# Attention plus low-rank FFN on one core: another order for the statistics of block 2, the first P tiles and the last P pairs

## The chip, the cores and the metric

The kernel runs on one core of one Trainium2 chip. The metric is the device time of one execution in microseconds (us). The core has five instruction queues that run on their own and meet only at semaphores: PE (matmul), DVE (vector), ACT (scalar), POOL (GpSimd) and SP, which here only issues DMAs. Each queue runs its instructions strictly in the order in which they are written, so an instruction that waits holds up all that is behind it on its engine.

## What is computed

For each of 8 blocks of 1024 rows and 256 columns (fp32):

```
xn  = layernorm(x)
q, k, v = xn @ wq.T + bq,  xn @ wk.T + bk,  xn @ wv.T + bv
a   = softmax(q @ k.T / 16) @ v
out = x + a + xn @ (W + up_aux @ lora_up @ lora_down @ down_aux).T + b
```

## The kernel before, in words

The scores are not made from q and k: the product of the two weight matrices is made once (`a_hi`, `a_lo`), then z = A xn once a block, and the scores are z times xn. An fp32 product is made of three matmuls on two parts, hi and lo: ACT copies a value rounded (the hi part), DVE or POOL subtracts to get the lo part, and PE does hi by hi, hi by lo, lo by hi (L968 to L970; L1059 to L1061 for P times V).

A block b is worked in two chunks c of 512 queries; g = 2b + c counts the 16 chunks, and LAST is 15. For each chunk the steps are:

- `scores(g, n)`, n = 0 to 7, on PE: 6 matmuls each, into 6 banks of PSUM. Tiles 0 to 3 go to `s_ps`, 4 and 5 to the two banks `g_ps`, 6 and 7 to `s_ps` 0 and 1 again.
- `make_tile_max(g, n)` on DVE (L793, L797): a running maximum over the eight tiles. `make_raw` on ACT (L627) copies tiles 0 and 1 out of their banks, so that tiles 6 and 7 can use them.
- `make_block_max`, `make_top` on DVE (L802 to L822): the maximum over partitions.
- `shift(g, i)` on DVE (L832), six of them, in the order of tiles 4, 5, 6, 7, 2, 3, and `shift_raw(g)` on POOL (L501) for tiles 0 and 1: scores minus the maximum, from PSUM to `s` in SBUF. They free the banks.
- `make_p` on ACT (L636): the exponential, in place. `make_p_hi(g, j)` on ACT (L643) rounds a pair of tiles, j = 0 to 3, and `make_p_lo` on POOL (L493) makes the lo part.
- `p_times_v(g, u)`, u = 0 to 3, on PE: 24 matmuls each, and `make_out` on DVE (L848, L850).

Beside these run the *groups* of the next block, four transposes and four z products (k = 0 to 3 and 4 to 7; blocks 0 and 1 only for the transposes) and eight products with the value and FFN weights (k = 8 to 15). `group(b, k)` is PE's part, `make_group_hi` ACT's (L576, L579, L583) and `make_group_lo` DVE's (L755, L760, L765 and L769). They use the two banks `g_ps` (block 0's k = 8 to 15: `o_ps`).

From block 2 (EARLY) on, x comes transposed from memory and is normed by POOL. The statistics go this way: `make_stats` and `make_mean_var` on DVE (L742, L748), `make_rstd` on POOL (L421 to L430), `make_stat_cols` on ACT (L609, 16 small copies), `make_stat_rows` on DVE (L781), `norm_x_t` on POOL (L479). The statistics of block b are also needed for the row constants e, which ACT makes from POOL's product (`make_prod`, L446 or L455; `make_e_sum`, L593; `make_e`, L600).

PE's loop at L1127 does, for g = 0 to 14: scores(g+1, 0) and (g+1, 1), two groups (place 0), scores(g+1, 2) to (g+1, 7), then p_times_v(g, 0) to (g, 3) with two groups behind each but the first (places 1 to 3). The waits that matter here are in `scores` (L1015):

```
n < 4    : wait shifted         (shift(g-1, n+2) has freed bank n)
n = 4, 5 : wait group_done      (both make_group_lo of place 0 have freed g_ps)
n = 6, 7 : wait raw_made, tile_max_made
```

In the last chunk the pairs of P go to buffers that block 6 has left (`p_pair`, L297). ACT makes all four p_hi up to LAST except pairs 2 and 3 of LAST, POOL makes the lo part of pair 0 of LAST, and DVE the rest (`make_last_p`, L834).

Of the kernel before, what the change touches and what calls it, by code (L numbers as in the profile page):

```python
# [5 lines left out]
def attention_plus_lora_ffn(  # L6
# [34 lines left out]
    B, S, D = x.shape  # L41
    PT = 128
    BANK = 512
    TILES = S // PT
# [38 lines left out]
    with ctx:  # L83
# [309 lines left out]
        def _(pool):  # L393
# [127 lines left out]
            for b in range(B):  # L521

                make_p_lo(CHUNKS * b)
                if b == 0:
                    make_rstd(EARLY, 0)
                shift_raw(CHUNKS * b + 1)
                if b + 1 == B:

                    make_p_lo(LAST, 1)
                    break  # L530
# [22 lines left out]
        def _(act):  # L553
# [131 lines left out]
            make_p(0, 4)  # L685
            make_p(0, 5)

            make_groups_hi(0, 0, 0)
            make_raw(1, 0)
            make_p_hi(0, 2)  # L690
            make_p(0, 6)
            make_p(0, 7)
            make_p_hi(0, 3)
            make_raw(1, 1)

            for g in range(LAST):
                b, c = divmod(g, CHUNKS)
                later = c == 1 and b + 2 < B
                if g > 0:
                    make_p_hi(g, 0)  # L700
                    make_raw(g + 1, 0)
                    make_p_hi(g, 1)
                    make_groups_hi(b, c, 0)
                    make_raw(g + 1, 1)
                    make_p_hi(g, 2)
                    make_p_hi(g, 3)
                if c == 0 and b + 2 < B:
                    make_stat_cols(b + 2)
# [18 lines left out]
                if c == 0 and b + 1 < B:  # L727
                    make_e_sum(b + 1, range(TILES))
                    make_e(b + 1)

        @block.vector
        def _(dve):
# [101 lines left out]
            def make_last_p(j):  # L834
                if j == 1:

                    dve.wait_ge(p_hi_made, PAIRS * LAST + 2)
                else:
                    dve.wait_ge(p_made, TILES * LAST + 2 * j + 2)
                    nc.vector.tensor_copy(p_pair(LAST, p_hi_sb, j), s_pair(j)).then_inc(last_p_hi_made, 1)  # L840
                    dve.wait_ge(last_p_hi_made, j - 1)
                nc.vector.tensor_tensor(p_pair(LAST, p_lo_sb, j), s_pair(j), p_pair(LAST, p_hi_sb, j).bitcast(f32),
                                        ALU.subtract).then_inc(last_p_lo_made, 1)
# [55 lines left out]
            dve.wait_ge(x_loaded[0], DMA)  # L899
            make_stats(EARLY, range(1))  # L900
            make_tile_max(0, 4)
            make_stats(EARLY, range(1, 2))
            make_tile_max(0, 5)
            make_stats(EARLY, range(2, 4))
            make_group_lo(0, 2 * NT + 2)
            make_stats(EARLY, range(4, 5))
            make_group_lo(0, 2 * NT + 3)
            make_stats(EARLY, range(5, 6))
# [6 lines left out]
            for i in range(3):  # L915
                shift(0, i)
            make_group_lo(0, 2 * NT + 6)
            shift(0, 3)
            shift(0, 4)
            make_group_lo(0, 2 * NT + 7)  # L920
            shift(0, 5)
            make_stats(EARLY, range(6, TILES))
            make_mean_var(EARLY)
            nc.vector.tensor_reduce(e_row_sum[:, :], e_row, AXIS, ALU.add).then_inc(e_row_sum_made, 1)

            for g in range(LAST):
# [7 lines left out]
                if b + 2 < B and c == 1:  # L934
                    make_stat_rows(b + 2)
                for n in range(2, TILES):
                    make_tile_max(g + 1, n)
                make_block_max(g + 1)
                make_top(g + 1)
                if g + 1 == LAST:  # L940
                    make_out(b, c * QT)
                shift(g + 1, 0)
                shift(g + 1, 1)
                if g + 1 < LAST:
                    make_out(b, c * QT)
# [3 lines left out]
                make_groups_lo(b, c, 1)  # L949
                if c == 1 and b + 3 < B:  # L950
# [6 lines left out]
                if g + 1 == LAST:  # L957
                    for j in range(1, PAIRS):
                        make_last_p(j)
# [5 lines left out]
        def _(pe):  # L965
# [73 lines left out]
            def p_times_v(g, u):  # L1039
# [10 lines left out]
                for j in range(PAIRS):  # L1050
                    if u == 0 and g == LAST and j > 0:
                        pe.wait_ge(last_p_lo_made, j)
# [118 lines left out]
```

## Time and profile before

| | us |
|---|---|
| median of 3 runs (lowest, highest) | 531.82 (531.72, 531.98) |
| the profiled execution | 531.98 |
| its span, first to last instruction | 530.2 |
| PE busy | 513.7 (97%) |
| DVE, ACT, POOL busy | 367.7, 276.1, 372.3 |

The profiled execution is the slowest of the three. Between its time and its span lie 1.8 us outside the trace. A matmul's end is modelled, so PE's state is better read from the starts of neighbouring matmuls than from its busy time. In a timeline row the brackets give the idle time of the engine before the instruction and what ended it.

### The profile page before, as it was taken

The numbers are of one execution on the slowest core, as the hardware profiler recorded it, in microseconds if no ns is written. First come the engines' busy times: TensorE is split into PE (matmuls) and PEld (weight loads), VectorE is DVE, ScalarE is ACT, GpSimd is POOL, SyncE is SP. The second block draws the span as 40 slices with busy tenths as digits, with TensorE's granted clock in tenths as the row PEclk, the third lists the DMA queues.
The fourth block names the chain that finished last, engine by engine and source line by source line (L and its number), as shares of the span: only waits on it lengthen the run. The fifth ranks groups of instructions, "written<-read, shape, count | busy, mean of one in ns | idle before, by whom it ended". The sixth has DMA issues, their size and how long they took to land.

```text
span 530.2 us, 8097 instructions
## 1 busy us (share of the span) xinstructions
PE 513.7 (97%) x2948; PEld 447.7 (84%) x2948; DVE 367.7 (69%) x839; ACT 276.1 (52%) x589; POOL 372.3 (70%) x221
## 2 busy tenths in 40 slices
PE   5998999999999999999999999999999999999997
PEld 4676797888978888888988889898988889888887
DVE  4778875976669674895839767596757748385692
ACT  2744677165663647357381565736574463724350
POOL 2832784986979866998669978698678976660730
PEclk9999999999999999999999999999999999999999
DMA  8020005000050001300040100501012010000002
GB/s 246 25 80 1 1 2 198 2 40 2 1 198 2 40 1 63 137 2 40 1 175 25 41 2 0 199 1 41 0 37 85 1 41 1 40 1 20 22 1 79
DMA packets 8694, 25.04 MB, mean 47 GB/s; under 512 B 1850, under 2 KB 3792, under 8 KB 7760
## 3 DMA queue, kind: packets, MB, share of 16 engines
q1 hardware_dynamic: 7328, 24.38, 12.9%
q8 instruction: 23, 0.38, 0.3%
q10 hardware_dynamic: 1328, 0.16, 0.2%
q14 instruction: 15, 0.12, 0.1%
HBM read 16.15 MB, written 8.39 MB: 46 GB/s over the span
## 4 chain that ended last, share of the span: by engine, by line
PE 84%; DVE 9%; ACT 4%; issue 1%; DMA 1%; POOL 0%; ACTq 0%; DVEq 0%; POOLq 0%
PE g_ps L968 11%; PE g_ps L970 10%; PE g_ps L969 10%; PE o_ps L1059 10%; PE o_ps L1061 10%; PE o_ps L1060 10%; PE s_ps L968 7%; PE s_ps L969 7%; PE s_ps L970 7%; DVE tile_max L797 1%; ACT prod L593 1%; ACT s L636 1%; DVE s L832 1%; DMA bk_col<-in_L_attn_bk 1%; ACT p_hi L643 1%
## 5 line engine op out<-in xcount | busy, mean ns | idle before, releaser
L493 POOL TENSOR_TENSOR p_lo<-s,p_hi 128x1024 fp32r<-128x1024 f32 x60 | 142.7, 2409 | 41.7 <-ACT p_hi L643 41.7
L636 ACT ACTIVATE s<-s,e 128x512 f32<-128x512 f32 x128 | 84.4, 714 | 127.1 <-DVE s L832 127.1
L1059 PE MATMUL o_ps<-v_hi,p_hi 128*128 128x258 f32 x480 | 136.1, 284 | 0.7 <-DVE base L850 0.7
L1061 PE MATMUL o_ps<-v_hi,p_lo 128*128 128x258 f32 x480 | 135.6, 282 | 0.0
L1060 PE MATMUL o_ps<-v_lo,p_hi 128*128 128x256 f32 x480 | 135.0, 281 | 0.0
L1060 PEld LDWEIGHTS o_ps<-v_lo,p_hi 128*128 128x128 f32 x480 | 91.1, 190 | 1.8
L1059 PEld LDWEIGHTS o_ps<-v_hi,p_hi 128*128 128x128 f32 x480 | 90.3, 188 | 2.7 <-DVE base L850 0.9
L1061 PEld LDWEIGHTS o_ps<-v_hi,p_lo 128*128 128x128 f32 x480 | 90.6, 189 | 0.0
L797 DVE SCALAR_TENSOR_TENSOR tile_max<-s_ps,e,tile_max 128x512 f32<-128x512 f32 x80 | 59.7, 746 | 27.6 <-PE s_ps L970 24.6
L501 POOL TENSOR_TENSOR s<-raw,tile_max 128x1024 f32<-128x1024 f32 x16 | 38.4, 2399 | 53.9 <-DVE tile_max L822 50.2
L968 PE MATMUL s_ps<-xt_hi,zt_hi 128*128 128x512 f32 x192 | 75.3, 392 | 0.1
L970 PE MATMUL s_ps<-xt_hi,zt_lo 128*128 128x512 f32 x192 | 74.8, 390 | 0.0
L969 PE MATMUL s_ps<-xt_lo,zt_hi 128*128 128x512 f32 x192 | 74.8, 390 | 0.0
L643 ACT ACTIVATE p_hi<-s 128x1024 fp32r<-128x1024 f32 x60 | 61.9, 1059 | 0.1
L479 POOL TENSOR_TENSOR x_t<-x_t,prod 128x1024 f32<-128x1024 f32 x24 | 57.7, 2403 | 0.9
L968 PE MATMUL g_ps<-vf_hi,xt_hi 128*128 128x512 f32 x112 | 44.7, 399 | 0.9 <-DVE s L832 0.5
L970 PE MATMUL g_ps<-vf_hi,xt_lo 128*128 128x512 f32 x112 | 44.3, 396 | 0.0
L969 PE MATMUL g_ps<-vf_lo,xt_hi 128*128 128x512 f32 x112 | 44.2, 395 | 0.0
L968 PEld LDWEIGHTS s_ps<-xt_hi,zt_hi 128*128 128x128 f32 x192 | 36.0, 188 | 8.3 <-DVE s L832 0.6
L970 PEld LDWEIGHTS s_ps<-xt_hi,zt_lo 128*128 128x128 f32 x192 | 36.0, 188 | 7.9
L583 ACT ACTIVATE v_hi<-g_ps 128x256 fp32r<-128x256 f32 x56 | 20.8, 385 | 42.0 <-PE g_ps L970 42.0
L969 PEld LDWEIGHTS s_ps<-xt_lo,zt_hi 128*128 128x128 f32 x192 | 36.1, 188 | 7.4
(143 smaller groups left out, 991.0 us busy)
## 6 DMA issues: line engine op xcount, KB each, us to landing
out<-base SPq DMA_DIRECT2D x15, 512.0 KB, 2.7
x_sb<-in_L_attn_x SPq DMA_DIRECT2D x7, 1024.0 KB, 8.0
x_t<-in_x_t SPq DMA_DIRECT2D x6, 1024.0 KB, 6.0
x_sb<-in_L_attn_x SPq DMA_DIRECT2D x4, 256.0 KB, 6.3
out<-base SPq DMA_DIRECT2D x4, 128.0 KB, 1.9
s<-in_L_attn_wk SPq DMA_DIRECT2D x1, 256.0 KB, 3.1
s<-in_L_attn_wq SPq DMA_DIRECT2D x1, 256.0 KB, 5.8
s<-in_L_attn_wv SPq DMA_DIRECT2D x1, 256.0 KB, 7.0
```

Source lines behind the costliest of these rows:

```text
L479: nc.gpsimd.tensor_tensor(x_t[:, :, half(h)], x_t[:, :, half(h)], stat_rows[:, row, half(h)].unsqueeze(1).to_broadcast([PT, DT, S // 2]), ...
L493: nc.gpsimd.tensor_tensor(p_pair(g, p_lo_sb, j), s_pair(j), p_pair(g, p_hi_sb, j).bitcast(f32), ALU.subtract).then_inc(p_lo_made, 1)
L501: nc.gpsimd.tensor_tensor(s[:, 0:RAW, :], raw[:, :, :], top[:, :].unsqueeze(1).to_broadcast([PT, RAW, Q]), ALU.subtract)\
L636: nc.scalar.activation(s[:, n, :], s[:, n, :], ACT.Exp, bias=e[b % 2][:, n:n + 1]).then_inc(p_made, 1)
L643: nc.scalar.activation(p_pair(g, p_hi_sb, j), s_pair(j), ACT.Copy).then_inc(p_hi_made, 1)
L797: nc.vector.scalar_tensor_tensor(tile_max[:, :], score_bank(n)[:, :], e[b % 2][:, n:n + 1], tile_max[:, :], ALU.add, ALU.max).then_inc(til ...
L968: nc.tensor.matmul(ps, left_hi(d), right_hi(d), start=(d == 0), stop=False)
L969: nc.tensor.matmul(ps, left_hi(d), right_lo(d), start=False, stop=False)
L970: mm = nc.tensor.matmul(ps, left_lo(d), right_hi(d), start=False, stop=(d == DT - 1))
L1059: nc.tensor.matmul(o[:, 0:D + ONES], hi, v_hi[i][:, n, :], start=first, stop=False)
L1060: nc.tensor.matmul(o[:, 0:D], hi, v_lo[i][:, n, :], start=False, stop=False)
L1061: mm = nc.tensor.matmul(o[:, 0:D + ONES], lo, v_hi[i][:, n, :], start=False, stop=last)
```

## The change

`shift_raw(1)` goes ahead of `make_rstd(2)` on POOL, and POOL makes the lo part of pairs 0 and 1 of the last chunk instead of pair 0 alone. On ACT, p_hi of pairs 2 and 3 of chunk 0 go ahead of the first two copies of transposes of block 1 (`make_groups_hi(0, 0, 0)`) and of `make_raw(1, 0)`. `make_stat_cols(2)` goes from the head of turn g = 0 to its end, behind `make_e(1)`. On DVE, the eight `make_stats` of block 2 leave chunk 0 and go between the tile maxima of chunk 1 (the last three behind the last of these); `make_mean_var(2)` goes behind the transposes' second pair. Four lo parts and six shifts of chunk 0 get another order: shift 0, shift 1, group 14, shift 2, shift 3, group 15, shift 4, shift 5. In turn g = 14, `make_out(7, 0)` goes behind the first two shifts, and DVE makes the P pairs 2 and 3 of the last chunk, no longer the lo part of pair 1.

```
--- before.py
+++ after.py
@@ -521,12 +521,12 @@
             for b in range(B):
 
                 make_p_lo(CHUNKS * b)
+                shift_raw(CHUNKS * b + 1)
                 if b == 0:
                     make_rstd(EARLY, 0)
-                shift_raw(CHUNKS * b + 1)
                 if b + 1 == B:
 
-                    make_p_lo(LAST, 1)
+                    make_p_lo(LAST, PAIRS // 2)
                     break
                 if b + 1 < EARLY:
                     make_prod(b + 1)
@@ -682,29 +682,25 @@
             make_group_hi(0, 2 * NT + 7)
             make_p(0, 3)
             make_p_hi(0, 1)
-            make_p(0, 4)
-            make_p(0, 5)
-
-            make_groups_hi(0, 0, 0)
-            make_raw(1, 0)
-            make_p_hi(0, 2)
-            make_p(0, 6)
-            make_p(0, 7)
-            make_p_hi(0, 3)
-            make_raw(1, 1)
+            for j in range(2, PAIRS):
+                make_p(0, 2 * j)
+                make_p(0, 2 * j + 1)
+                make_p_hi(0, j)
 
             for g in range(LAST):
                 b, c = divmod(g, CHUNKS)
                 later = c == 1 and b + 2 < B
                 if g > 0:
                     make_p_hi(g, 0)
-                    make_raw(g + 1, 0)
+                make_raw(g + 1, 0)
+                if g > 0:
                     make_p_hi(g, 1)
-                    make_groups_hi(b, c, 0)
-                    make_raw(g + 1, 1)
+                make_groups_hi(b, c, 0)
+                make_raw(g + 1, 1)
+                if g > 0:
                     make_p_hi(g, 2)
                     make_p_hi(g, 3)
-                if c == 0 and b + 2 < B:
+                if c == 0 and 0 < b < B - 2:
                     make_stat_cols(b + 2)
                 make_p(g + 1, 0)
                 make_p(g + 1, 1)
@@ -727,6 +723,8 @@
                 if c == 0 and b + 1 < B:
                     make_e_sum(b + 1, range(TILES))
                     make_e(b + 1)
+                    if b == 0:
+                        make_stat_cols(EARLY)
 
         @block.vector
         def _(dve):
@@ -832,13 +830,11 @@
                 nc.vector.tensor_tensor(s[:, n, :], score_bank(n)[:, :], top[:, :], ALU.subtract).then_inc(shifted, 1)
 
             def make_last_p(j):
-                if j == 1:
-
-                    dve.wait_ge(p_hi_made, PAIRS * LAST + 2)
-                else:
-                    dve.wait_ge(p_made, TILES * LAST + 2 * j + 2)
-                    nc.vector.tensor_copy(p_pair(LAST, p_hi_sb, j), s_pair(j)).then_inc(last_p_hi_made, 1)
-                    dve.wait_ge(last_p_hi_made, j - 1)
+                dve.wait_ge(p_made, TILES * LAST + 2 * j + 2)
+                if j == PAIRS // 2:
+                    dve.wait_ge(pv_mm, TILES * (B - 1))
+                nc.vector.tensor_copy(p_pair(LAST, p_hi_sb, j), s_pair(j)).then_inc(last_p_hi_made, 1)
+                dve.wait_ge(last_p_hi_made, j - 1)
                 nc.vector.tensor_tensor(p_pair(LAST, p_lo_sb, j), s_pair(j), p_pair(LAST, p_hi_sb, j).bitcast(f32),
                                         ALU.subtract).then_inc(last_p_lo_made, 1)
 
@@ -896,31 +892,24 @@
             make_tile_max(0, 3)
             make_group_lo(0, 2 * NT)
             make_group_lo(0, 2 * NT + 1)
-            dve.wait_ge(x_loaded[0], DMA)
-            make_stats(EARLY, range(1))
             make_tile_max(0, 4)
-            make_stats(EARLY, range(1, 2))
             make_tile_max(0, 5)
-            make_stats(EARLY, range(2, 4))
             make_group_lo(0, 2 * NT + 2)
-            make_stats(EARLY, range(4, 5))
             make_group_lo(0, 2 * NT + 3)
-            make_stats(EARLY, range(5, 6))
             make_tile_max(0, 6)
             make_tile_max(0, 7)
             make_block_max(0)
             make_group_lo(0, 2 * NT + 4)
             make_top(0)
             make_group_lo(0, 2 * NT + 5)
-            for i in range(3):
-                shift(0, i)
+            shift(0, 0)
+            shift(0, 1)
             make_group_lo(0, 2 * NT + 6)
+            shift(0, 2)
             shift(0, 3)
+            make_group_lo(0, 2 * NT + 7)
             shift(0, 4)
-            make_group_lo(0, 2 * NT + 7)
             shift(0, 5)
-            make_stats(EARLY, range(6, TILES))
-            make_mean_var(EARLY)
             nc.vector.tensor_reduce(e_row_sum[:, :], e_row, AXIS, ALU.add).then_inc(e_row_sum_made, 1)
 
             for g in range(LAST):
@@ -933,20 +922,23 @@
                 make_groups_lo(b, c, 0)
                 if b + 2 < B and c == 1:
                     make_stat_rows(b + 2)
+                if g == 0:
+                    dve.wait_ge(x_loaded[0], DMA)
                 for n in range(2, TILES):
                     make_tile_max(g + 1, n)
+                    if g == 0:
+                        make_stats(EARLY, range(n - 2, n - 1 if n < TILES - 1 else TILES))
                 make_block_max(g + 1)
                 make_top(g + 1)
-                if g + 1 == LAST:
-                    make_out(b, c * QT)
                 shift(g + 1, 0)
                 shift(g + 1, 1)
-                if g + 1 < LAST:
-                    make_out(b, c * QT)
+                make_out(b, c * QT)
                 for i in range(2, HELD):
                     shift(g + 1, i)
                 make_out(b, c * QT + 1)
                 make_groups_lo(b, c, 1)
+                if c == 0 and b == 0:
+                    make_mean_var(EARLY)
                 if c == 1 and b + 3 < B:
                     dve.wait_ge(x_loaded[(b + 3) % 2], DMA * ((b + 4) // 2))
                     make_stats(b + 3, range(TILES // 2))
@@ -955,8 +947,8 @@
                     make_stats(b + 3, range(TILES // 2, TILES))
                     make_mean_var(b + 3)
                 if g + 1 == LAST:
-                    for j in range(1, PAIRS):
-                        make_last_p(j)
+                    make_last_p(2)
+                    make_last_p(3)
                 make_groups_lo(b, c, 2)
             for t in range(TILES - QT - 1, TILES):
                 make_out(B - 1, t)
@@ -1048,8 +1040,8 @@
                 q = slice(u * PT, (u + 1) * PT)
                 o = o_ps[u % 2]
                 for j in range(PAIRS):
-                    if u == 0 and g == LAST and j > 0:
-                        pe.wait_ge(last_p_lo_made, j)
+                    if u == 0 and g == LAST and j >= PAIRS // 2:
+                        pe.wait_ge(last_p_lo_made, j - 1)
                     elif u == 0:
                         pe.wait_ge(p_lo_made, PAIRS * g + j + 1)
                     for m in range(2):
```

## Rows read from the trace of the kernel before

**Rows 1.** Part 1 of the page: busy time, share of the span, instructions.
```profile
PE 513.7 (97%) x2948; PEld 447.7 (84%) x2948; DVE 367.7 (69%) x839; ACT 276.1 (52%) x589; POOL 372.3 (70%) x221
```

**Rows 2.** Waits of PE over the whole run: total us, times, longest.
```profile
PE g_ps L968 <- DVE xt_lo L755: 2.0, 3, 1.1
...
PE o_ps L1059 <- DVE v_hi L842: 0.9, 1, 0.9
```

**Rows 3.** Timeline of PE, 45 to 62 us: start, us, instruction.
```profile
50.17 0.50 PE L968 MATMUL s_ps<-xt_hi,zt_hi 128*128 128x512 f32 x1
...
56.59 0.39 PE L969 MATMUL s_ps<-xt_lo,zt_hi 128*128 128x512 f32 x1
56.82 0.39 PE L970 MATMUL s_ps<-xt_hi,zt_lo 128*128 128x512 f32 x1
58.33 0.50 PE L968 MATMUL g_ps<-xt_hi,zt_hi 128*128 128x512 f32 x1 [1.12 <-DVE xt_lo L755]
```

**Rows 4.** Timeline of DVE, 30 to 112 us.
```profile
48.25 1.27 DVE L832 TENSOR_TENSOR s<-g_ps,tile_max 128x512 f32<-128x512 f32 x2
...
50.04 0.41 DVE L765 TENSOR_TENSOR v_lo<-o_ps,v_hi 128x256 fp32r<-128x256 f32 x1
...
53.84 0.74 DVE L742 BATCH_NORM_STATS2 stats<-x_sb 128x6 f32<-128x256 f32 x2
...
56.99 1.28 DVE L755 TENSOR_TENSOR xt_lo<-g_ps,xt_hi 128x512 fp32r<-128x512 f32 x2
...
64.10 0.75 DVE L797 SCALAR_TENSOR_TENSOR tile_max<-s_ps,e,tile_max 128x512 f32<-128x512 f32 x1 [0.61 <-PE s_ps L970]
64.89 0.71 DVE L802 STREAM_TRANSPOSE tile_max_t<-tile_max 128x512 f32<-128x512 f32 x1
```

**Rows 5.** Timeline of ACT, 30 to 112 us.
```profile
49.59 0.36 ACT L583 ACTIVATE v_hi<-o_ps 128x256 fp32r<-128x256 f32 x1
...
55.38 1.06 ACT L576 ACTIVATE xt_hi<-g_ps 128x512 fp32r<-128x512 f32 x2
56.33 0.59 ACT L627 ACTIVATE raw<-s_ps 128x512 f32<-128x512 f32 x1
56.81 1.06 ACT L643 ACTIVATE p_hi<-s 128x1024 fp32r<-128x1024 f32 x1
...
60.10 0.58 ACT L627 ACTIVATE raw<-s_ps 128x512 f32<-128x512 f32 x1
64.67 4.01 ACT L609 ACTIVATE stat_cols<-norm_stats 32x16 f32<-32x16 f32 x16 [4.00 <-POOL norm_stats L426]
```

**Rows 6.** Chain that ended last, 80 to 92 us: start, us, what.
```profile
83.50 3.20 ACT prod L593 x16
```

**Rows 7.** Timeline of PE, 88 to 92.2 us.
```profile
91.31 0.47 PE L968 MATMUL g_ps<-xt_hi,zt_hi 128*128 128x512 f32 x1 [0.26 <-DVE base L769]
```

**Rows 8.** Timeline of POOL, 30 to 112 us.
```profile
62.66 0.22 POOL L421 TENSOR_TENSOR var_eps<-mean_var,eps_all 128x8 f32<-128x8 f32 x1
...
70.97 5.05 POOL L446 TENSOR_TENSOR prod<-x_t,e_row 128x512 f32<-128x512 f32 x4
75.97 4.63 POOL L437 TENSOR_TENSOR base<-x_sb,bias_all 128x2048 f32<-128x2048 f32 x1
```

**Rows 9.** Timeline of DVE, 445 to 531 us.
```profile
512.41 1.23 DVE L842 TENSOR_TENSOR v_lo<-s,xt_hi 128x1024 fp32r<-128x1024 f32 x1 [0.65 <-ACT xt_hi L643]
```

**Rows 10.** Busy time by stretch; granted clock follows POOL.
```profile
527.00:529.00 2.00, 0.09 (x1) 0.00 (x0) 0.65 (x2) 0.00 (x0) 0.00 (x0) 1.00 0.15 52
529.00:530.20 1.20, 0.00 (x0) 0.00 (x0) 0.00 (x0) 0.00 (x0) 0.00 (x0) 0.50 0.07 23
```

**Rows 11.** Timeline of PE, 5 to 20 us.
```profile
10.92 0.55 PE L968 MATMUL s_ps<-p_hi 128*128 128x256 f32 x1
...
13.19 0.41 PE L969 MATMUL s_ps<-p_hi 128*128 128x256 f32 x1
13.40 0.41 PE L970 MATMUL s_ps<-p_hi 128*128 128x256 f32 x1
```

More of the change, by code:

```diff
@@ L684, in _ @@
             make_p_hi(0, 1)
[L685 to L694, printed above, removed]
+            for j in range(2, PAIRS):
+                make_p(0, 2 * j)
+                make_p(0, 2 * j + 1)
+                make_p_hi(0, j)
             for g in range(LAST):
@@ L729, in _ @@
                     make_e(b + 1)
+                    if b == 0:
+                        make_stat_cols(EARLY)
         @block.vector
@@ L914, in _ @@
             make_group_lo(0, 2 * NT + 5)
-            for i in range(3):
-                shift(0, i)
+            shift(0, 0)
+            shift(0, 1)
             make_group_lo(0, 2 * NT + 6)
+            shift(0, 2)
             shift(0, 3)
+            make_group_lo(0, 2 * NT + 7)
             shift(0, 4)
-            make_group_lo(0, 2 * NT + 7)
             shift(0, 5)
-            make_stats(EARLY, range(6, TILES))
-            make_mean_var(EARLY)
             nc.vector.tensor_reduce(e_row_sum[:, :], e_row, AXIS, ALU.add).then_inc(e_row_sum_made, 1)
@@ L935, in _ @@
                     make_stat_rows(b + 2)
+                if g == 0:
+                    dve.wait_ge(x_loaded[0], DMA)
                 for n in range(2, TILES):
                     make_tile_max(g + 1, n)
+                    if g == 0:
+                        make_stats(EARLY, range(n - 2, n - 1 if n < TILES - 1 else TILES))
                 make_block_max(g + 1)
                 make_top(g + 1)
-                if g + 1 == LAST:
-                    make_out(b, c * QT)
                 shift(g + 1, 0)
                 shift(g + 1, 1)
-                if g + 1 < LAST:
-                    make_out(b, c * QT)
+                make_out(b, c * QT)
                 for i in range(2, HELD):
@@ L949, in _ @@
                 make_groups_lo(b, c, 1)
+                if c == 0 and b == 0:
+                    make_mean_var(EARLY)
                 if c == 1 and b + 3 < B:
@@ L957, in _ @@
                 if g + 1 == LAST:
-                    for j in range(1, PAIRS):
-                        make_last_p(j)
+                    make_last_p(2)
+                    make_last_p(3)
                 make_groups_lo(b, c, 2)
```

35 lines of the change are left out of this document (15 added, 20 removed).

## The prediction, made before the changed kernel ran

> **What bounds the kernel now.** I began with the page's busy times. PE is busy for 513.7 of 530.2 us [rows 1], and each queue is in order, so the change can gain only where PE stands still, and loses wherever it makes PE stand still anew. Next I took PE's waits: the three for a lo part of the transposes come to 2.0 us and the one for the last P pairs to 0.9 [rows 2]. The timelines then show where they lie. PE issues the last matmul of scores(1, 3) at 56.82; one issue slot is 0.23 (56.59 to 56.82), so it could go on at 57.05, but scores(1, 4) starts at 58.33 [rows 3]. It waits until both lo parts of the transposes of block 1 have freed the two g_ps banks: DVE makes them from 56.99 to 58.27 [rows 4], when ACT has copied the hi parts from 55.38 to 56.44 [rows 5]. A second such place is scores(2, 4) at 91.31 [rows 7]: there the chain of waits runs through ACT, whose e sums of block 1 begin at 83.50 [rows 6], and which goes on without a break to the value groups that free g_ps. So of all that the change moves, what counts is what stands on ACT and DVE ahead of these two frees, and ahead of the maximum of a chunk.
>
> **The change part by part**, against the profiled execution, 531.98 us. Its sum is carried as the delay of PE.
>
> *Shifts and lo parts of chunk 0.* scores(1, 0) waits for shift 2. Before: shifts 0, 1, 2, then group 14's lo part at 50.04 [rows 4], and PE starts at 50.17 [rows 3]. Now group 14 stands ahead of shift 2, and its v_hi is ready only at 49.59 + 0.36 = 49.95 [rows 5]. Shifts 0 and 1 take 48.25 to 49.46 [rows 4], DVE idles to 49.98, the two operations of the group take 0.66, the shift 0.6: 51.25, so scores(1, 0) starts at 51.3, 1.15 later. The transposes come behind it, and scores(1, 3) now issues its last at about 57.6, still ahead of what follows. Cost by itself: nothing, as the next wait is longer.
>
> *ACT order of chunk 0.* Before, ACT did the two transposes' hi parts at 55.38, raw at 56.33, then p_hi 2, p 6, p 7, p_hi 3 from 56.81 to 60.10 [rows 5], 3.29 us. Now these 3.29 come first, then raw (56.33 to 56.81, 0.48), then the hi parts: they begin at 55.38 + 3.29 + 0.48 = 59.15, with about 0.1 for the new joints 59.25. The first ends 0.6 later, at 59.85; DVE's pair of lo parts takes 1.28 [rows 4] and ends at 61.15; PE goes on at 61.2 instead of 58.33 [rows 3]. **Plus 2.9 us.** Nothing hides it: PE is in order, and behind scores(1, 4) stands all that PE has. The bounds are 2.4 (ACT without joints, DVE's second lo part right behind ACT) and 3.8 (all of ACT's 3.77 passed on). p_hi 2 and 3 come 1.4 us earlier, and so POOL's lo parts, but p_times_v(0, 0) did not wait for them.
>
> *Statistics of block 2.* The five single ones and the pair filled idle time of DVE, and their going gains nothing there. The last pair and make_mean_var stood at 53.84 to 55.2 [rows 4] ahead of tile_max(1, 0), and go too; that gain is lost, as DVE now waits for ACT's hi parts. In chunk 1, one of them behind each of tile maxima 2 to 6 is hidden: a maximum (0.67 between neighbours) and 0.35 are less than the 1.37 that PE takes for a tile. The last three stand behind tile_max(1, 7) and ahead of the transpose of the maximum. Before, these two are 0.79 apart, 64.10 and 64.89 [rows 4], of which 0.12 is the wait for the result; now 0.67 + 3 x 0.33 = 1.66. Every shift of chunk 1, the out in between and the lo part that z group (1, 4) waits for follow, and PE waited for that already. **Plus 0.9 us** (bounds 0.3, if p_times_v(0, 0) and (0, 1) absorb part, and 1.2). make_mean_var, 0.6 us, delays out(0, 2), for which nobody waits soon.
>
> *POOL.* make_rstd(2) waits for mean_var now at about 78.9 (74.5 before for the lo part ahead of it, plus 3.8, plus 0.6), with prod(1) and x_bias(1) behind it. It takes 2.3 (its first step begins at 62.66 [rows 8], ACT has the result at 64.67 [rows 5], one small step follows). prod takes 5.05 and x_bias 4.63 [rows 8]: prod ends at 86.3, x_bias at 90.9. ACT wants the first pair of prod at 83.50 + 3.8 = 87.3 [rows 6] and the last 2.4 later: hidden by 3 us. x_bias is wanted by DVE at 90.1 + 3.8 or later: hidden. If POOL were 3 us slower still, e would be late by the rest. SP: the load of x_t for block 2 waits for prod(1), the load of block 3 for x_bias(1); they go 1.4 and about 5 us later than the rest moves, with more than 8 us to spare each.
>
> *stat_cols(2).* Its 16 copies take 4.01 us [rows 5]. At 64.67 they lay in time in which ACT waited for POOL and then for shifts. Now they stand behind make_e(1), in the unbroken ACT chain to scores(2, 4): e sums, e, **stat_cols**, p_hi, raw, p_hi, two v_hi, then four DVE operations, then PE at 91.31 [rows 6, 7]. Nothing in this chain waits for anything else, so they move PE in full: **plus 3.95 us** (bounds 3.4, if DVE and PE catch up a little, and 4.1). PE's idle time there, 0.26 [rows 7], becomes some 4.2.
>
> *The tail.* DVE used to make three lo parts and two copies between 512.41 and 517.45, and PE waited 0.9 for the last [rows 2, 9]. Now it makes two and two: at 1.23 [rows 9] for a lo part and 0.65 for a copy some 3.8 us, begun when p 5 is there, about 513.1. p comes 0.5 earlier, as two shifts stand ahead of out(7, 0). The last lo part is ready at 516.95, 0.5 sooner. out(7, 0) itself is 1.35 later; that holds p_times_v(14, 2) for 0.8, but (14, 3) waited anyway and moves by 0.15. POOL's lo part of pair 1 comes at 514.4, and PE asks for it at 515.2. **Minus 0.5 us** (bounds minus 1.0 and plus 0.8).
>
> *The clock.* PE now stands still for about 3.3 us at 58 to 61 and 4.2 at 95 to 99. Behind the last matmul, which ends at 527.09, the granted clock is 1.00 to 529 and 0.50, that is 1.2 GHz, from 529 on [rows 10]: some 2 us of rest were enough there, while the 1.3 us at 57 changed nothing. So I expect it to fall in or behind each of the two stalls. At the lower level matmuls take twice the time: at 13.19 and 13.40 one of 256 columns takes 0.21, while one of 512 takes 0.23 at 56.59 [rows 11, 3]. There PE had been at work since 10.92, 2.5 us, and was still slow [rows 11]. So a fall costs at least half of 2.5 to 3 us. Were it to last over the four score tiles behind the stall (5.6 us of work) it would cost 5.6. I take 1.4 for the first and 1.2 for the second, where DVE is behind PE and takes a little: **plus 2.6 us** (bounds 0 and 6). The Trainium skill, TensorE: Matmul & The Clock Gate, The HAM clock gate, has the engine fall back only after a wholly idle window; by that the first stall would be on the edge and the second over it, and the time 1.4 less. That row speaks for an earlier fall.
>
> Sum: 2.9 + 0.9 + 3.95 - 0.5 = 7.25, and 2.6 for the clock: 9.85. 531.98 + 9.85 = 541.8. The median before is 0.16 below the profiled execution; I take it off and forecast **541.6 us**.
>
> **The rivals.**
> 1. *One fall of the clock, or none.* For it: the first stall is short, and where a fall comes may differ from run to run. One fall gives 540.3, none 531.82 + 7.25 = 539.1.
> 2. *Half of the stalls.* ACT's new order finds idle time that I do not see (a wait in chunk 0 that the earlier p_hi takes away), so that only stat_cols remains: 3.95 - 0.5, with a fall 536.5. Against it: ACT is without a gap from 53.2 to 60.7.
> 3. *Not slower: DVE was what held both places.* If scores(1, 4) were held by DVE's 1.36 us of statistics at 53.84 and not by ACT, PE would go on 0.7 us sooner, and with the tail's 0.5, and stat_cols inside ACT's idle time, the time would be 530.6. It decides if ACT reaches the hi parts by 57. Against it: 3.29 us are put ahead of them in the same queue.
> 4. *POOL late.* rstd(2), prod(1) and x_bias(1) are 2 to 3 us longer by contention, so that e(1) is late. Then ACT's chain starts up to 2 us later: 543.5.
>
> **How the numbers follow.** Forecast with two falls 0.48; one fall 0.28; none 0.08; rival 2 0.07; rival 4 0.06; rival 3 0.03. The range 538.4 to 543.6 leaves out rivals 2 and 3 and a clock that stays low for long. A change within 0.2% (1.1 us) could not be told from none; slower 0.96, same 0.01, faster 0.03.
>
> **What would show it.** In the profile after: PE's start of scores(1, 4) at about 61.2 with a wait for the transposes' lo part; a POOL rest of 4 us ahead of rstd(2); three statistics between the last maximum and the transpose of chunk 1; the 16 copies directly behind e(1), and PE's next start in g_ps 4 us late; the clock at 0.5 for some us behind each. It would be wrong if ACT had idle time between e(1) and p_hi, or if PE's gap at the second place were under 3 us.

## The result and the profile after

The changed kernel takes 543.72 us (median of 4 runs, 543.24 to 544.0), the kernel before 531.78 us (the median here has one more run than the table ahead, and lies 0.04 lower). The ratio is 1.0223, with a 95% interval of 1.0205 to 1.0241. The forecast was 541.6 us, with a range of 538.4 to 543.6: the direction and the two places of the loss were right, and the time lies 0.1 us above the range. The profiled execution took 543.78 us, 11.80 more than that of before; its span is 542.0.

The page's line of busy times, beside [rows 1]: PE has the same 2948 matmuls, and 4 us more of busy time, which is about what the two stretches of matmuls at half speed below cost.

```profile
PE 517.8 (96%) x2948; PEld 450.6 (83%) x2948; DVE 368.4 (68%) x838; ACT 276.2 (51%) x589; POOL 374.5 (69%) x222
```

PE's waits over the whole run (total us, times, longest), beside [rows 2]. The wait for a lo part of the transposes now has a longest piece of 3.2 us, and a wait for a value group of 4.3 us is there, of which the kernel before had 0.3:

```profile
PE g_ps L960 <- DVE base L767: 4.3, 1, 4.3
PE g_ps L960 <- DVE xt_lo L753: 4.1, 3, 3.2
...
PE o_ps L1051 <- DVE v_hi L838: 1.3, 2, 0.9
```

The first place, in PE's timeline (start, us, instruction), beside [rows 3]. The last matmul of scores(1, 3) is issued at 57.42 and scores(1, 4) starts at 60.98, instead of 58.33. From there the starts lie 0.43 apart, not 0.23:

```profile
57.42 0.39 PE L962 MATMUL s_ps<-xt_hi,zt_lo 128*128 128x512 f32 x1
60.98 0.79 PE L960 MATMUL g_ps<-xt_hi,zt_hi 128*128 128x512 f32 x1 [3.17 <-DVE xt_lo L753]
61.58 0.63 PE L961 MATMUL g_ps<-xt_lo,zt_hi 128*128 128x512 f32 x1
62.00 0.63 PE L962 MATMUL g_ps<-xt_hi,zt_lo 128*128 128x512 f32 x1
```

ACT's timeline, beside [rows 5]. The p_hi of pair 2 comes first (55.26), the hi parts of the transposes only at 59.02, before 55.38. The second place is in the same view: the 16 copies of stat_cols stand between e(1) and p_hi:

```profile
55.26 1.06 ACT L643 ACTIVATE p_hi<-s 128x1024 fp32r<-128x1024 f32 x1
...
59.02 1.08 ACT L576 ACTIVATE xt_hi<-g_ps 128x512 fp32r<-128x512 f32 x2
...
92.01 4.00 ACT L609 ACTIVATE stat_cols<-norm_stats 32x16 f32<-32x16 f32 x16
96.03 1.06 ACT L643 ACTIVATE p_hi<-s 128x1024 fp32r<-128x1024 f32 x1
```

DVE's timeline, beside [rows 4]. The pair of lo parts follows ACT at 59.64, after a rest of 3.52. Behind the last tile maximum of chunk 1 (68.32) stand three statistics, and the transpose starts 1.65 later, where it was 0.79:

```profile
59.64 1.29 DVE L753 TENSOR_TENSOR xt_lo<-g_ps,xt_hi 128x512 fp32r<-128x512 f32 x2 [3.52 <-ACT xt_hi L576]
...
68.32 0.75 DVE L795 SCALAR_TENSOR_TENSOR tile_max<-s_ps,e,tile_max 128x512 f32<-128x512 f32 x1 [0.28 <-PE s_ps L962]
68.99 1.07 DVE L740 BATCH_NORM_STATS2 stats<-x_sb 128x6 f32<-128x256 f32 x3
69.97 0.70 DVE L800 STREAM_TRANSPOSE tile_max_t<-tile_max 128x512 f32<-128x512 f32 x1
```

PE at the second place, beside [rows 7]: scores(2, 4) starts at 100.39, instead of 91.31, after 4.26 us of rest, and here too the starts behind it lie 0.43 apart (100.95, 101.38).

```profile
100.39 0.77 PE L960 MATMUL g_ps<-xt_hi,zt_hi 128*128 128x512 f32 x1 [4.26 <-DVE base L767]
```

Busy time by stretch: start and end, length, then PE, weight loads, DVE, ACT and POOL, then the granted clock, beside [rows 10]. The clock is 0.50, that is 1.2 GHz, for the first 3.3 us behind the first wait, and for the last 1.9 us of the second wait and 4.9 us of matmuls behind it:

```profile
58.00:60.90 2.90, 0.00 (x0) 0.00 (x0) 1.26 (x3) 2.58 (x5) 2.90 (x2) 1.00 0.00 0
61.00:64.30 3.30, 3.30 (x8) 2.62 (x9) 2.26 (x5) 0.00 (x0) 0.12 (x1) 0.50 0.00 0
...
98.50:100.30 1.80, 0.00 (x0) 0.00 (x0) 1.48 (x5) 1.80 (x5) 1.80 (x2) 0.50 0.00 0
100.40:105.30 4.90, 4.90 (x12) 3.84 (x13) 4.25 (x5) 1.05 (x2) 4.90 (x3) 0.50 0.01 2
105.40:110.00 4.60, 4.60 (x29) 4.08 (x28) 3.00 (x5) 0.00 (x0) 4.52 (x3) 1.00 0.00 0
```

POOL's timeline, beside [rows 8]: it rests 4.32 us for mean_var, and prod and x_bias come behind. They are done at 92.3, and p_lo of chunk 1 has to wait for ACT all the same:

```profile
80.39 0.20 POOL L421 TENSOR_TENSOR var_eps<-mean_var,eps_all 128x8 f32<-128x8 f32 x1 [4.32 <-DVE mean_var L746]
...
87.68 4.62 POOL L437 TENSOR_TENSOR base<-x_sb,bias_all 128x2048 f32<-128x2048 f32 x1
97.17 9.38 POOL L493 TENSOR_TENSOR p_lo<-s,p_hi 128x1024 fp32r<-128x1024 f32 x4 [4.86 <-ACT p_hi L643]
```

The delay of PE against the profile before can be read off the starts of the same instruction in both. Each row's term is its delay less that of the row above:

| PE starts | before | after | delay | term | measured | forecast |
|---|---|---|---|---|---|---|
| group (0, 14) | 45.56 | 45.32 | -0.24 | start of the run | -0.24 | 0 |
| scores(1, 4) | 58.33 | 60.98 | 2.65 | ACT's order | 2.89 | 2.9 |
| p_times_v(0, 0) | 63.90 | 68.12 | 4.22 | clock, first fall | 1.57 | 1.4 |
| z group (1, 4) | 74.05 | 79.13 | 5.08 | three statistics | 0.86 | 0.9 |
| scores(2, 4) | 91.31 | 100.39 | 9.08 | stat_cols | 4.00 | 3.95 |
| p_times_v(1, 0) | 96.87 | 108.23 | 11.36 | clock, second fall | 2.28 | |
| group (1, 10) | 102.87 | 113.99 | 11.12 | taken back by DVE's lag | -0.24 | 1.2 with the row above |
| p_times_v(14, 0) | 501.82 | 512.89 | 11.07 | all in between | -0.05 | 0 |
| last out (DVE) | 527.33 | 539.14 | 11.81 | last chunk | 0.74 | -0.5 |

So over thirteen turns of the loop, from g = 1 to g = 14, nothing was lost or gained; the loss is in the first 105 us and in the last 26. Two terms are off: the second fall of the clock, 2.04 net where 1.2 was forecast, and the last chunk, whose sign is wrong.

The last chunk, in DVE's timeline, beside [rows 9]: the copy of pair 2 takes 1.87 us and that of pair 3, the same instruction, 0.69.

```profile
524.27 1.87 DVE L836 CAST xt_lo<-s 128x1024 fp32r<-128x1024 f32 x1 [0.92 <-ACT s L636]
526.17 1.23 DVE L838 TENSOR_TENSOR v_hi<-s,xt_lo 128x1024 fp32r<-128x1024 f32 x1
527.31 0.69 DVE L836 CAST xt_lo<-s 128x1024 fp32r<-128x1024 f32 x1
```

POOL's timeline of the same stretch: it makes the lo parts of pairs 0 and 1, from 520.77 to 525.59. The long copy ends 0.55 behind that end.

```profile
520.77 4.82 POOL L493 TENSOR_TENSOR v_lo<-s,xt_hi 128x1024 fp32r<-128x1024 f32 x2 [0.75 <-ACT xt_hi L643]
```

### The profile page after: what moved, and what is told of

It is laid out like the page before. It is cut to its first block, busy times and chain, and to the rows that moved or that the text cites. A ratio compares the mean times of both kernels' runs of the same rounds, so it can differ in the third digit from the quotient of the medians.

```text
span 542.0 us, 8097 instructions
## 1 busy us (share of the span) xinstructions
PE 517.8 (96%) x2948; PEld 450.6 (83%) x2948; DVE 368.4 (68%) x838; ACT 276.2 (51%) x589; POOL 374.5 (69%) x222
## 4 chain that ended last, share of the span: by engine, by line
PE 83%; DVE 8%; ACT 6%; issue 2%; DMA 1%; ACTq 0%; POOL 0%; DVEq 0%; POOLq 0%
PE g_ps L960 11%; PE g_ps L961 10%; PE g_ps L962 10%; PE o_ps L1051 10%; PE o_ps L1053 9%; PE o_ps L1052 9%; PE s_ps L960 7%; PE s_ps L962 7%; PE s_ps L961 7%; ACT s L636 2%; DVE tile_max L795 1%; ACT prod L593 1%; DVE s L830 1%; ACT p_hi L643 1%; DMA bk_col<-in_L_attn_bk 1%
```

## The experiments

All are timed against the kernel before on the same chip, which took 531.46 to 531.51 us there. Each time is a median.

### The last chunk alone

The edit is the change's own for the last chunk; its lines in `make_last_p` and in PE's wait are left out here.

```diff
-                    make_p_lo(LAST, 1)
+                    make_p_lo(LAST, PAIRS // 2)
...
-                if g + 1 == LAST:
-                    make_out(b, c * QT)
                 shift(g + 1, 0)
                 shift(g + 1, 1)
-                if g + 1 < LAST:
-                    make_out(b, c * QT)
+                make_out(b, c * QT)
...
-                    for j in range(1, PAIRS):
-                        make_last_p(j)
+                    make_last_p(2)
+                    make_last_p(3)
```

> The kernel before with the change's last chunk alone: out(7, 0) behind two shifts, POOL makes the lo parts of pairs 0 and 1, DVE pairs 2 and 3. Theory (a DVE copy does not run while POOL works on its lo part): the first copy of DVE takes 1.87 us instead of 0.69 as in the changed kernel, PE waits for pairs 2 and 3, the run is 0.5 to 0.8 us slower than before, about 532.5. Rival (the sum of the prediction, nothing in the way of the copy): 0.5 faster, 531.3. If the 1.87 us belong to something earlier in the changed kernel, the copy takes 0.69 here.

Measured: 532.44 us against 531.46, ratio 1.0011 [0.9996, 1.0026]: 1.0 us, whose interval still reaches no change. The trace is clear where the time is not: DVE's timeline has the long copy again, 1.89 us, on a chunk whose predecessors are those of before. So it belongs to the last chunk alone.

```profile
513.11 1.89 DVE L838 CAST xt_lo<-s 128x1024 fp32r<-128x1024 f32 x1 [0.93 <-ACT s L636]
...
516.17 0.69 DVE L838 CAST xt_lo<-s 128x1024 fp32r<-128x1024 f32 x1
```

POOL has the two lo parts from 509.61 to 514.45, and the copy ends at 515.00:

```profile
509.61 4.84 POOL L493 TENSOR_TENSOR v_lo<-s,xt_hi 128x1024 fp32r<-128x1024 f32 x2 [0.76 <-ACT xt_hi L643]
```

### The copy as a two-operand instruction

On the kernel with the last chunk alone, DVE's two copies become the maximum of a tile with itself.

```diff
-nc.vector.tensor_copy(p_pair(LAST, p_hi_sb, j), s_pair(j))
+nc.vector.tensor_tensor(p_pair(LAST, p_hi_sb, j), s_pair(j), s_pair(j), ALU.max)
```

> The kernel before with the change's last chunk, and DVE's two copies of the last P pairs written as the maximum of a tile with itself: the same values from an operation with two operands, which take 1.23 us each instead of 0.69 (the lo parts of the same size take 1.23). Theory (only the copy waits for POOL, the two-operand form does not): the first takes 1.2 to 1.3 us and ends 0.6 before where the copy ended, though POOL is still at its lo part; the second takes 0.54 more, so the sum is that of the last chunk alone, 532.4, within 0.2. Rival (all of DVE waits while POOL works): the first takes 1.9 or more, 533.

Measured: 533.30 us against 531.51, ratio 1.0035 [1.0021, 1.0049]. My theory that only the copy waits fell, and the rival holds. DVE's timeline: the first takes 2.40 us, the second, alone, 1.22.

```profile
512.69 2.40 DVE L838 TENSOR_TENSOR xt_lo<-s 128x1024 fp32r<-128x1024 f32 x1 [0.92 <-ACT s L636]
...
516.27 1.22 DVE L838 TENSOR_TENSOR xt_lo<-s 128x1024 fp32r<-128x1024 f32 x1
```

POOL's pair ends at 514.01 in this run, and the first maximum at 515.09, 1.08 later: it too ends as if it did nearly all of its work behind POOL's end.

### One more POOL instruction beside the copies of the kernel before

```diff
                     make_p_lo(LAST, 1)
+                    pool.wait_ge(p_made, TILES * LAST + 6)
+                    nc.gpsimd.tensor_tensor(prod[:, 0:4, :], x_t[:, :, 0:Q], x_t[:, :, 0:Q], ALU.subtract)
```

> The kernel before, with one more POOL instruction of 2.4 us (a subtraction of 128x1024 in SBUF, into a tile that nobody reads), started when p 5 of the last chunk is there, so beside DVE's first copy and the lo part ahead of or behind it. Theory (a DVE instruction that reads two tiles of SBUF, or copies from SBUF, does not start while POOL has one running, and the other way round): DVE's chain of lo parts and copies is stretched by what POOL's instruction overlaps, 1 to 2.4 us, PE waits for pairs 1 to 3 that much longer, 532.5 to 533.9. Rival (the long copy came from its place in the new order of the last chunk, not from POOL): no change, 531.5.

Measured: 533.26 us against 531.49, ratio 1.0039 [1.0024, 1.0054]; the rival had no change. The timelines of DVE and POOL show how it is shared out. The copy that began at 513.28, just ahead of POOL's instruction at 513.33, keeps its 0.69; the lo part behind it, 1.22 otherwise, takes 2.80 and ends at 516.81, 1.08 behind POOL's end; POOL's own instruction keeps its 2.40, so the theory's "and the other way round" is not borne out.

```profile
513.28 0.69 DVE L842 CAST xt_lo<-s 128x1024 fp32r<-128x1024 f32 x1
514.01 2.80 DVE L844 TENSOR_TENSOR v_hi<-s,xt_lo 128x1024 fp32r<-128x1024 f32 x1
```

```profile
513.33 2.40 POOL L531 TENSOR_TENSOR prod<-x_t 128x1024 f32<-128x1024 f32 x1 [1.13 <-ACT s L638]
```

### The last chunk without POOL's lo part of pair 1

The last chunk alone once more, and of it one instruction is left out: the kernel does not make the lo part of pair 1, and PE multiplies by what the buffer holds.

```diff
                 for j in range(pairs):
+                    if g == LAST and j == 1:
+                        continue
...
                     elif u == 0:
-                        pe.wait_ge(p_lo_made, PAIRS * g + j + 1)
+                        if g == LAST and j == 1:
+                            pe.wait_ge(p_hi_made, PAIRS * LAST + 2)
+                        else:
+                            pe.wait_ge(p_lo_made, PAIRS * g + j + 1)
```

> The last chunk of the change on the kernel before, without POOL's lo part of pair 1 of the last chunk: this work is left out, and PE multiplies by what the buffer holds. Theory (that instruction is what the copy waits for): DVE's first copy takes 0.69, the last lo part comes 1.2 earlier than in the last chunk alone (532.44), and the time is what the prediction's sum had, 0.5 below before: 531.0 to 531.3. Rival (something else in the way): 532.4.

Measured: 530.99 us against 531.49, ratio 0.9992 [0.9982, 1.0001]: the 0.5 us of the prediction's sum as the medians have it, at the edge of what can be told from nothing. DVE's timeline: the copy takes 0.69 again, and the two copies and two lo parts take 3.82 in all, from 512.63 to 516.45. Against the last chunk with POOL's work (0.98 above before) it is 1.5 better.

```profile
512.63 0.69 DVE L840 CAST xt_lo<-s 128x1024 fp32r<-128x1024 f32 x1 [0.92 <-ACT s L638]
...
515.22 1.23 DVE L842 TENSOR_TENSOR v_hi<-s,xt_lo 128x1024 fp32r<-128x1024 f32 x1
```

Together the four show that it is POOL's instruction that stretches a DVE instruction which reads two tiles of SBUF or copies one, by nearly as much as POOL still has to run: by 1.20 where POOL had 1.34 left (513.11 to 514.45), by 1.18 where it had 1.32, by 1.58 where it had 1.72. POOL's instruction never got longer (2.40 beside DVE, 2.41 alone), so only DVE paid. The Trainium skill, SBUF — State Buffer, SBUF: two separate sides, describes such a lock: VectorE and GpSimd share one port pair, held for a whole instruction by whichever of the two starts first, while the other is fully blocked; VectorE wants it in its two-port modes and, against a GpSimd instruction that reads SBUF, with two SBUF inputs. The traces agree as far as DVE waits for POOL. They do not bear out the other direction: DVE's copy that began 0.05 ahead of POOL's instruction did not make that one longer. There the measurement decides, with the caution that a span on POOL is rough.

### ACT's order alone

```diff
-            make_p(0, 4)
-            make_p(0, 5)
-
+            for j in range(2, PAIRS):
+                make_p(0, 2 * j)
+                make_p(0, 2 * j + 1)
+                make_p_hi(0, j)
+            make_raw(1, 0)
             make_groups_hi(0, 0, 0)
-            make_raw(1, 0)
-            make_p_hi(0, 2)
-            make_p(0, 6)
-            make_p(0, 7)
-            make_p_hi(0, 3)
             make_raw(1, 1)
```

> The kernel before with ACT's new order of chunk 0 alone (p_hi of pairs 2 and 3 ahead of raw and of the hi parts of the transposes). Theory: scores(1, 4) starts 2.7 to 2.9 us later, near 61.1, whatever DVE's order, and the granted clock falls to 0.5 for one stretch of 3.4 us, 1.4 to 1.7 more: 536.1 to 536.4. Rival (DVE's order of shifts is what makes half of the 2.9): scores(1, 4) at 59.8 and no fall of the clock, 533.2.

Measured: 536.35 us against 531.46, ratio 1.0096 [1.0079, 1.0113], runs from 535.98 to 537.39. scores(1, 4) starts at 60.89; this run is 0.34 ahead of the profile before at group (0, 14), so the delay is 2.90. Behind it PE's matmuls lie 0.43 apart until 63.9, and z group (1, 4) starts at 78.00, another 1.39 late. The rival's 533.2 is out: DVE's order has no part in it. PE's rest is longer here than in the changed kernel (4.03 against 3.17), as scores(1, 0) to (1, 3) are not late; the start behind it is the same.

```profile
60.89 0.80 PE L965 MATMUL g_ps<-xt_hi,zt_hi 128*128 128x512 f32 x1 [4.03 <-DVE xt_lo L752]
```

### stat_cols alone, and the same with PE kept at work

```diff
-                if c == 0 and b + 2 < B:
+                if c == 0 and 0 < b < B - 2:
                     make_stat_cols(b + 2)
...
                     make_e(b + 1)
+                    if b == 0:
+                        make_stat_cols(EARLY)
```

> The kernel before with make_stat_cols(2) moved behind make_e(1) and nothing else. Theory: PE's start of scores(2, 4) moves from 91.3 by 4.0 us to 95.3, and the clock falls behind it and costs 1.5 to 2.3 us, less 0.24 that DVE's lag takes: 537.1 to 537.9. Rival (the copies run in rests of ACT): under 534. Rival (the second fall needed the first): 4.0 alone, 535.8.

Measured: 537.42 us against 531.46, ratio 1.0110 [1.0091, 1.0128], runs from 536.43 to 538.42. PE starts scores(2, 4) at 94.88 in a run that is 0.45 ahead at group (0, 14), so the delay is 4.02.

```profile
94.88 0.76 PE L970 MATMUL g_ps<-xt_hi,zt_hi 128*128 128x512 f32 x1 [4.27 <-DVE base L771]
```

Busy time by stretch of the profiled run, the fastest but one: no matmul from 91.0 to 94.4, then 2.9 us of matmuls at 0.50, then 1.00 again. The clock did not fall at the first place in this run, so the fall at the second does not need one there, and that rival is out.

```profile
91.00:94.40 3.40, 0.00 (x0) 0.00 (x0) 1.08 (x4) 3.40 (x7) 2.75 (x2) 1.00 0.00 0
94.50:97.80 3.30, 2.92 (x7) 2.37 (x8) 3.20 (x5) 1.44 (x2) 3.30 (x2) 0.50 0.00 0
97.90:100.00 2.10, 2.10 (x10) 1.69 (x9) 1.88 (x3) 0.00 (x0) 2.10 (x2) 1.00 0.02 4
```

The second kernel adds 19 matmuls that nobody reads, ahead of PE's wait for scores(2, 4):

```diff
+            def fill(n, operand):
+                for _ in range(n):
+                    nc.tensor.matmul(o_ps[0][:, :], operand[:, 0, 0:PT], operand[:, 0, 0:Q], start=True, stop=True)
...
+                    if g == 2 and n == 4:
+                        pe.wait_ge(out_made, QT)
+                        fill(19, xt_hi[1])
                     pe.wait_ge(group_done, groups_begun(g - 1) if g else 2 * NT)
```

> The kernel with make_stat_cols(2) moved alone (537.42), with 19 matmuls of 512 columns that nobody reads put into PE's wait ahead of scores(2, 4). Theory: the granted clock stays at 1.00 and what is left is the wait of the copies alone, 4.0 us: 535.5, with the spread of its runs under 1 us (2.0 us without the filling). Rival (the fall of the clock costs nothing there, since DVE is behind PE): 537.4.

Measured: 535.74 us against 531.49, ratio 1.0082 [1.0065, 1.0099], runs from 535.65 to 535.94. The clock is 1.00 in both stretches:

```profile
91.00:95.00 4.00, 4.00 (x19) 3.13 (x18) 1.68 (x5) 4.00 (x8) 3.34 (x2) 1.00 0.00 0
95.00:98.50 3.50, 3.50 (x16) 2.88 (x16) 3.40 (x4) 0.94 (x1) 3.50 (x2) 1.00 0.00 0
```

More work for PE made the run 1.7 us faster (1.0110 against 1.0082 of before), and the spread of its runs fell from 2.0 to 0.3 us. The two 95% intervals just overlap, but the slowest of these runs (535.94) lies under the fastest of the others (536.43). What is left, 4.25, is the copies' wait of 4.0 and 0.2 that I don't assign.

### The changed kernel with both waits filled

```diff
+                    if g == 1 and n == 4:
+                        pe.wait_ge(group_done, NG)
+                        fill(14, xt_hi[0])
+                    if g == 2 and n == 4:
+                        pe.wait_ge(out_made, QT)
+                        fill(19, xt_hi[1])
```

> The changed kernel with 14 and 19 matmuls of 512 columns put into PE's two long waits, 3.2 and 4.3 us of work whose result nobody reads. They do not shorten a wait. Theory (PE at rest is what lowers the clock): the granted clock stays at 1.00 throughout and the time drops by 1.57 + 2.04 = 3.6 us, to 540.1 (539.8 to 540.6). Rival (the low stretches cost nothing of their own, the delays are waits): 543.7 or above, as 33 matmuls are added.

Measured: 540.50 us against 531.46, ratio 1.0165 [1.0150, 1.0180], runs from 539.75 to 540.67; the mean granted clock of the profiled execution is 1.000, and the added matmuls made neither wait longer: scores(1, 4) starts at 60.56 in a run that is 0.68 ahead at group (0, 14), so its delay is 2.91, against 2.89 without them.

```profile
core 0: 538.6 us, clock 1.000
```

Against before it loses 9.0 where the changed kernel loses 11.9: the two falls cost 2.9 us in the medians, 3.3 between the two profiled runs, and 3.6 by the table above.

### Three statistics later

```diff
-                        make_stats(EARLY, range(n - 2, n - 1 if n < TILES - 1 else TILES))
+                        make_stats(EARLY, range(n - 2, n - 1 if n < TILES - 1 else n - 2))
...
                 if c == 0 and b == 0:
+                    make_stats(EARLY, range(5, TILES))
                     make_mean_var(EARLY)
```

> The changed kernel with the last three make_stats of block 2 moved from behind the last tile maximum of chunk 1 to directly ahead of make_mean_var(2). Theory: the transpose of the maximum starts 0.79 behind the last tile maximum, as before; PE's z group (1, 4) comes 0.9 us earlier, and the time is 0.9 less than that of the changed kernel, 542.8. Rival (the shift order alone moved it): no change.

Measured: 543.15 us against 531.51, ratio 1.0218 [1.0203, 1.0233]; that is only 0.3 us less than the changed kernel's excess, and the two intervals overlap, so the time doesn't show the term. The trace does. DVE's timeline has the transpose 0.86 behind the last maximum, not 1.65:

```profile
69.67 0.75 DVE L795 SCALAR_TENSOR_TENSOR tile_max<-s_ps,e,tile_max 128x512 f32<-128x512 f32 x1 [0.28 <-PE s_ps L963]
70.53 0.71 DVE L800 STREAM_TRANSPOSE tile_max_t<-tile_max 128x512 f32<-128x512 f32 x1
```

PE needs 11.59 from scores(1, 7) at 68.11 to z group (1, 4) at 79.70, where the changed kernel needs 12.37 (66.76 to 79.13): 0.78 less. What hides it is the clock, by stretches: in this run the first low stretch has 6.0 us of matmuls and the second 3.3, where the profile of the changed kernel has 3.3 and 4.9.

```profile
61.10:67.10 6.00, 6.00 (x14) 4.74 (x15) 3.48 (x7) 0.00 (x0) 0.10 (x1) 0.50 0.01 3
...
101.30:104.60 3.30, 3.30 (x9) 2.58 (x8) 3.16 (x4) 0.70 (x1) 3.30 (x2) 0.50 0.00 0
```

### DVE's order of the shifts alone

```diff
-            for i in range(3):
-                shift(0, i)
+            shift(0, 0)
+            shift(0, 1)
             make_group_lo(0, 2 * NT + 6)
+            shift(0, 2)
             shift(0, 3)
+            make_group_lo(0, 2 * NT + 7)
             shift(0, 4)
-            make_group_lo(0, 2 * NT + 7)
             shift(0, 5)
```

> The kernel before with DVE's new order of the shifts and lo parts of chunk 0 alone. Theory (the prediction's step): scores(1, 0) starts 1.15 later, near 51.0, and PE is through with scores(1, 3) at 57.8, before the g_ps banks are free, so scores(1, 4) stays at 58.1 to 58.3 and the time is the same. Rival: the 1.15 us are passed on in full, 532.6.

Measured: 531.96 us against 531.49, ratio 1.0009 [1.0000, 1.0019]. By the times it is a loss of about 0.5 whose interval reaches down to none; neither theory had it, and the trace bears it out. scores(1, 0) starts at 51.12, and scores(1, 4) at 58.65, 0.6 late (the run is 0.27 ahead at group (0, 14)). DVE's timeline says why: shift 4 now stands behind group 15, so two shifts are left at 52.97, the statistics follow, and the transposes' lo parts come at 57.32 instead of 56.99, the same 0.6 late. In the changed kernel ACT's longer wait covers it.

```profile
52.97 1.28 DVE L832 TENSOR_TENSOR s<-s_ps,tile_max 128x512 f32<-128x512 f32 x2
...
57.32 1.28 DVE L755 TENSOR_TENSOR xt_lo<-g_ps,xt_hi 128x512 fp32r<-128x512 f32 x2
```

### The other way round

On the kernel before, the hi parts of the transposes go to the front on ACT, and the last statistics of block 2 behind the lo parts on DVE:

```diff
+            make_groups_hi(0, 0, 0)
             make_p(0, 4)
             make_p(0, 5)
-
-            make_groups_hi(0, 0, 0)
             make_raw(1, 0)
...
-            make_stats(EARLY, range(6, TILES))
-            make_mean_var(EARLY)
...
                 make_groups_lo(b, c, 0)
+                if g == 0:
+                    make_stats(EARLY, range(6, TILES))
+                    make_mean_var(EARLY)
```

> The kernel before, turned the other way: on ACT the hi parts of the transposes of block 1 go ahead of p 4 and p 5, and on DVE the last two make_stats and make_mean_var(2) go from ahead of tile_max(1, 0) to behind the transposes' lo parts. Theory (what stands on ACT and DVE ahead of the free of the two g_ps banks is PE's wait there, 1.28 us): scores(1, 4) starts right behind scores(1, 3), and the time falls by 1.1 to 1.3 us, to 530.3. Rival (the wait comes back at p_times_v(0, 0), as p_hi and p_lo of pairs 2 and 3 are later): no change.

Measured: 530.18 us against 531.51, ratio 0.9973 [0.9961, 0.9985]: 1.33 less, where 1.1 to 1.3 was expected. scores(1, 4) starts 1.28 earlier than before (56.49, in a run 0.56 ahead at group (0, 14)).

The next adds one piece of the change, shifts 0 and 1 of the last chunk ahead of out(7, 0).

```diff
-                if g + 1 == LAST:
-                    make_out(b, c * QT)
                 shift(g + 1, 0)
                 shift(g + 1, 1)
-                if g + 1 < LAST:
-                    make_out(b, c * QT)
+                make_out(b, c * QT)
```

> The kernel just described, and of the change's last chunk only the order of DVE: shifts 0 and 1 ahead of out(7, 0). POOL and DVE share the P pairs as before. Theory: p is 0.45 us earlier, no copy of DVE falls beside a POOL instruction, and the last lo part comes 0.45 earlier: 0.3 to 0.5 us less than the kernel just described, 529.9. Rival: out(7, 0) being later costs what it gains.

Measured: 529.97 us against 531.51, ratio 0.9969 [0.9958, 0.9981]. It beats both the kernel before and the changed one. That the second step gains is not settled by the times (0.2, inside the interval); in its trace PE's last wait for a P pair is 0.65 us beyond a matmul's slot, where it was 1.05 before and with the first step alone. PE's timeline at the first place: scores(1, 4) follows scores(1, 3) without a wait.

```profile
56.77 0.39 PE L967 MATMUL s_ps<-xt_hi,zt_lo 128*128 128x512 f32 x1
57.00 0.45 PE L965 MATMUL g_ps<-xt_hi,zt_hi 128*128 128x512 f32 x1
```

## Why the prediction was right and wrong, step by step

- **Shifts and lo parts of chunk 0**: right in the changed kernel (scores(1, 0) starts at 51.16, 1.23 late against 1.15 forecast, and is covered). "Cost by itself: nothing" is wrong on the kernel before, where it costs about 0.5: I followed shift 2 and not shift 4, which goes behind group 15.
- **ACT's order**: right, 2.89 against 2.9, and 2.90 when done alone.
- **Statistics**: right, 0.86 against 0.9. Moving them back gives 0.78 in the trace.
- **POOL and SP**: right that they are hidden. POOL rested 4.32 us for mean_var, and nobody waited for prod, x_bias or the loads.
- **stat_cols**: right, 4.00 against 3.95.
- **The tail**: wrong, and the larger of the two misses: minus 0.5 forecast, plus 0.74 measured, 1.2 us. The step that failed is "at 1.23 for a lo part and 0.65 for a copy some 3.8 us": it took durations that DVE has with POOL at rest, and gave them to a stretch in which the change had just put a second POOL instruction. Without that instruction the chain takes 3.82, what I had forecast, and with it 4.99 (524.27 to 529.26). The order of the shifts, the ACT times and the two-and-two count were right. The bound of plus 0.8 held it.
- **The clock, first fall**: the mechanism was right, and so was the size here, 1.57 against 1.4, and 1.39 alone. That it was near is in part luck: in the kernel with three statistics later the same wait is followed by 6.0 us of slow matmuls and not 3.3, and costs 2.85 (from scores(1, 4) to p_times_v(0, 0) PE needs 8.42, before 5.57, in the changed kernel 7.14).
- **The clock, second fall**: the mechanism was right and the size was not: 2.04 net against 1.2. I had PE come back to full speed after 2.5 to 3 us of work; here it took 4.9. The same wait in the kernel with stat_cols alone had 2.9, so the length differs from run to run, and the forecast should have had both values in its range. Why it differs stays open. The step that failed is "There PE had been at work since 10.92, 2.5 us, and was still slow", which misread [rows 11]: the same view has PE at work from 6.61 on with no wait, so at 13.40 it had worked for 6.8 us and was still at 0.21 for 256 columns. The forecast then took about half of 2.5 us, its own "at least", as the size; half of 6.8 would have covered what came. (The granted clock is shown as 1.00 in that stretch; only the distance of the starts shows the low speed.)

```profile
6.61 2.07 PE L1067 MATMUL s_ps<-s,base 128*128 128x256 f32 x4 [6.61 <-DVE base L735]
8.48 0.85 PE L1072 MATMUL o_ps<-bk_col,base 128*128 128x1 f32 x4
9.19 1.84 PE L1077 MATMUL o_ps<-bk_col,s 128*128 128x1 f32 x8
```

- **The range**: it left out, in its own words, a clock that stays low for long, and it had no case in which the tail and the clock both come out dear, though each had been priced from both sides. Either miss alone would have stayed inside.

Of the rivals, one fall of the clock or none (540.3 or 539.1) did not come: it fell twice. With both waits filled, so that it does not fall, the time is 540.5, 9.0 above before; the forecast's other terms come to 7.25, and the tail's miss of 1.24 is the larger part of what is between. That ACT's new order finds idle time, that DVE held both places, and that POOL is late have no part.

## What to carry to other kernels

Where PE is 97% busy and every queue is in order, the price of moving work is found by asking what then stands ahead of the instruction that frees PE's next bank: a few us of copies at the wrong place of ACT's queue cost PE their whole length. A rest that long has a second price, the matmuls at half speed behind it, and that price varies between runs and can hide a smaller effect; the traces, compared start by start, show what the medians cannot. And a duration from a profile is good only with the same neighbour: before work is split between DVE and POOL, look at whether both then read SBUF at the same time.

## What the runs showed of the hardware

- DVE and POOL: a copy of 128x1024 in SBUF took 0.69 alone and 1.87 beside a POOL subtraction, a two-operand instruction 1.22 alone and 2.40 or 2.80; the copies ended 0.55 and the two-operand instructions 1.08 behind POOL's end. POOL's took 2.40 or 2.41 in either case. A copy that had begun before POOL's kept its 0.69. I had not expected that the copy or the two-operand instruction would get longer.
- The clock: in four profiles with six waits of 3.2 to 4.3 us the granted clock fell to 0.50 each time, between 1.9 us ahead of the wait's end and 0.3 us behind the first matmul, and stayed there for 2.9 to 6.0 us of matmuls, one and the same wait for 3.3 in one run and 6.0 in another; the wait of 1.1 to 1.3 us at the first place did not bring it down. Matmuls of 512 columns then start 0.43 apart instead of 0.23. Matmuls without use in the wait kept it at 1.00.
